# A sparse mixture of experts in 36 tiles of 256 rows, three and a half of them shared by halves, instead of 39 tiles of one expert each

### What is the reference?

```python
gate = (rms_w * (x * rsqrt(mean(x * x) + EPS))) @ wg_W + wg_b + (genre_embed @ gg_W + gg_b)
topk_w, topk_i = top_k(softmax(gate), 2)
cw = sum(one_hot(topk_i, 8) * topk_w[..., None], axis=-2)
h1 = relu(einsum('bsh,ehm->bsem', x, W1) + b1)
h2 = relu(einsum('bsem,emn->bsen', h1, W2) + b2)
out_e = einsum('bsen,enh->bseh', h2, W3) + b3
x = x + einsum('bseh,bse->bsh', out_e, cw)
```

### What does the change do?

An expert's rows are now padded to 128 slots instead of 256. At most 71 halves of 128 slots can then be needed. Slots are laid out as 32 tiles of one expert, three tiles whose two halves may belong to different experts, and a last tile of which only one half is computed: 36 tiles. The halves that fill no tile of an expert stand from the end backwards. In the shared tiles each half has its own weights and parameters: the matmuls of layers 1 and 2 take 128 columns instead of 256, twice as many; ACT's relu, DVE's last operation and POOL's copy of parameters are done by halves; and POOL waits for the first half's addition to the output before it starts the second's. The last tile's layer 3 is done by parts, as soon as each half of the hidden layer is ready. DVE's table computation has other operations (the number of an expert's full tiles by rounding, and the slots beyond them). The constant iota_r, which POOL wrote whole, is now a row of 256 numbers from POOL, spread by ACT; `tokv` and `values` are finished on POOL instead of DVE. The first experts' weight sums stand one batch earlier among PE's one-hot matmuls, and 96 instead of 64 matmuls on unused data stand before the first tile. The six last tiles are unrolled instead of three.

The diff, cut to its core:

```diff
@@ -36,9 +36,15 @@
 KM = M // P
 T = 256
 SUB = T // P
-TILES = (2 * N - E) // T + E
+MOST = (2 * N - E) // P + E
+FULL = 2 * N // T
+PAIRS = (MOST - 2 * FULL + 1) // 2
+TILES = FULL + PAIRS
 COLS = TILES * SUB
-MAXT = N // T
+NAMES = FULL + 2 * PAIRS
 RING = 3
...
-T_FIRST = 2 * N // T // E
+LOOPED = FULL // RING * RING
+assert (TILES - RING) % RING == 0 and TILES - RING >= LOOPED
+LEAST = (2 * N // P - E) // 2
...
-SUMS_BEHIND_BATCH = 4
+SUMS_BEHIND_BATCH = 3
 OUT_PARTS = 8
 BATCH_OF_EXPERTS = 5
 WARM_START = 24
-WARM_TILES = 64
+WARM_TILES = 96
...
-            pool.iota(tokv[:, :], pattern=[[1, J]], base=-N // 2, channel_multiplier=J,
+            link(pool.iota(tokv[:, :], pattern=[[1, J]], base=-N // 2, channel_multiplier=J,
+                           allow_small_or_imprecise_dtypes=True))
+            link(pool.tensor_scalar(tokv[P // 2:P, :], tokv[P // 2:P, :], 1.0, None, ALU.add))
+            pool.tensor_copy(values[:, 0, 0:J], tokv[:, :])
+            pool.tensor_copy(values[:, 0, J:2 * J], tokv[:, :]).then_inc(s_const, 1)
...
+            pool.iota(iota_one[:, :], pattern=[[-1, T]], base=0, channel_multiplier=0,
                       allow_small_or_imprecise_dtypes=True).then_inc(s_iota, 1)
...
@@ -460,29 +503,37 @@
             def copy_columns(to, table, i, signal):
                 pool.tensor_copy(to, table[:, bass.ds(i * SUB, SUB)]).then_inc(signal, 1)
-            def gather(s, rows):
-                for u in range(SUB):
+            def gather(i, s, rows):
+                for u in range(halves_of(i)):
                     pool.indirect_dma_start(
                         out=xg[:, s, u, :], out_offset=None, in_=x,
...
             def copy_parameters(i, s):
-                e = pool.value_load(etile[0:1, bass.ds(i, 1)], min_val=0, max_val=E - 1)
-                pool.tensor_copy(cprm[:, s, :], prm[:, :, :].rearrange("p e c -> p (e c)")
-                                 [:, bass.ds(e * PRM, PRM)]).then_inc(s_prm, 1)
-            def add_rows(i, s):
-                for u in range(SUB):
+                for u in range(halves_of(i) if paired(i) else 1):
+                    e = pool.value_load(etile[0:1, bass.ds(name_at(i, u), 1)], min_val=0, max_val=E - 1)
+                    ins = pool.tensor_copy(parameters_of(i, s, u), prm[:, :, :].rearrange("p e c -> p (e c)")
+                                           [:, bass.ds(e * PRM, PRM)])
+                ins.then_inc(s_prm, 1)
+            def add_rows(i, s, last=False):
+                for u in range(halves_of(i)):
+                    if paired(i) and u:
+                        pool.wait_ge(s_add, (i * SUB + u) * 16)
+                        pool.sem_inc(s_own, 1)
+                    if last:
+                        pool.wait_ge(s_y, 2 * i + 2 + u)
+                        pool.sem_inc(s_own, 1)
                     pool.indirect_dma_start(
                         out=out, out_offset=bass.IndirectOffsetOnAxis(ap=cto[:, s, u:u + 1].bitcast(U32), axis=0),
                         in_=yb[:, s, u, :], in_offset=None, bounds_check=N - 1, oob_is_err=False,
                         compute_op=ALU.add,
                     ).then_inc(s_add, 16)
-            def step(i, s, first=False, late=None, next2=True, next3=True):
+            def step(i, s, first=False, late=None, next2=True, next3=True, last=False):
                 s2 = (s + 2) % RING
                 copy_columns(cto[:, s, :], tab_to, i, s_idx)
                 if next3:
@@ -490,7 +541,7 @@
                     copy_columns(cfrom[:, s, :], tab_from, i + 3, s_idx)
                     pool.wait_ge(s_idx, 2 * i + 2)
...
+            act.activation(iota_r, iota_one[:, :].unsqueeze(2).to_broadcast([P, T, BATCH]), ACT.Copy).then_inc(s_spread, 1)
...
             for q in range(2 * FRONT):
@@ -603,16 +657,21 @@
                 done, signal, to = ((s_l1, s_h1f, h1_32), (s_l2, s_h2f, h2_32))[layer]
                 for b in range(2):
                     act.wait_ge(done, 2 * i + b + 1)
+                    parts, wide = (halves_of(i), P) if paired(i) else (1, T)
                     for a in range(2):
                         m = 2 * b + a
-                        act.activation(to[:, m * T:(m + 1) * T], ps_h[layer][b][:, a * T:(a + 1) * T], ACT.Relu,
-                                       bias=cprm[:, slot, 4 + 4 * layer + m:5 + 4 * layer + m],
-                                       scale=cprm[:, slot, layer:layer + 1]).then_inc(signal, 1)
-            def weigh(i, slot):
-                act.wait_ge(s_y32, i + 2)
+                        for u in range(parts):
+                            prm_u = parameters_of(i, slot, u)
+                            ins = act.activation(to[:, m * T + u * wide:m * T + (u + 1) * wide],
+                                                 ps_h[layer][b][:, a * T + u * wide:a * T + (u + 1) * wide], ACT.Relu,
+                                                 bias=prm_u[:, 4 + 4 * layer + m:5 + 4 * layer + m],
+                                                 scale=prm_u[:, layer:layer + 1])
+                        ins.then_inc(signal, 1)
...
-            link(dve.scalar_tensor_tensor(key, ntile, float(E), rank[:, :], ALU.mult, ALU.add))
+            count = rows(running)[:, :, J - 1]
+            link(dve.tensor_scalar(floors, count, -0.5, FLOOR, ALU.add, ALU.add))
+            dve.tensor_scalar(odd, count, (P - 1) / 2, FLOOR_P, ALU.add, ALU.add)
+            link(dve.scalar_tensor_tensor(key, floors, FLOOR, rank[:, :], ALU.subtract, ALU.add))
+            dve.tensor_scalar(full_rows, floors, FLOOR, None, ALU.subtract)
             link(dve.tensor_tensor(above, key.unsqueeze(1).to_broadcast([P, E, E]),
                                    key.unsqueeze(2).to_broadcast([P, E, E]), ALU.is_gt))
-            dve.tensor_tensor(weighed, above, ntile.unsqueeze(1).to_broadcast([P, E, E]), ALU.mult)
             link(dve.tensor_reduce(rank_of, above, AX.X, ALU.add))
-            dve.tensor_tensor(at_rank, rank_of.unsqueeze(1).to_broadcast([P, E, E]),
-                              i_tile[:, 0:E].unsqueeze(2).to_broadcast([P, E, E]), ALU.is_equal)
-            link(dve.tensor_reduce(first_slot, weighed, AX.X, ALU.add))
-            link(dve.tensor_tensor(at_rank, at_rank, i_tile[:, 0:E].unsqueeze(1).to_broadcast([P, E, E]), ALU.mult))
-            dve.tensor_tensor(tile_end, first_slot, ntile, ALU.add)
+            dve.tensor_tensor(weighed, above, full_rows.unsqueeze(1).to_broadcast([P, E, E]), ALU.mult)
+            link(dve.tensor_tensor(at_rank, rank_of.unsqueeze(1).to_broadcast([P, E, E]),
+                                   i_rank[:, :].unsqueeze(2).to_broadcast([P, E, E]), ALU.is_equal))
+            dve.tensor_reduce(first_slot, weighed, AX.X, ALU.add)
+            link(dve.tensor_tensor(at_rank, at_rank, i_rank[:, :].unsqueeze(1).to_broadcast([P, E, E]), ALU.mult))
             link(dve.tensor_reduce(order_f, at_rank, AX.X, ALU.add))
             dve.tensor_copy(order[:, :], order_f).then_inc(s_order, 1)
-            link(dve.tensor_scalar(first_slot, first_slot, float(T), None, ALU.mult))
+            link(dve.scalar_tensor_tensor(odd, odd, FLOOR_P, full_rows, ALU.subtract, ALU.subtract))
+            dve.tensor_tensor(rows_end, first_slot, full_rows, ALU.add)
+            link(dve.scalar_tensor_tensor(weighed, above, 0.0, odd.unsqueeze(1).to_broadcast([P, E, E]),
+                                          ALU.is_equal, ALU.mult))
+            dve.scalar_tensor_tensor(odd_rank, odd, 1.0 / P, rank_of, ALU.mult, ALU.mult)
+            link(dve.tensor_reduce(half_at, weighed, AX.X, ALU.add))
+            link(dve.tensor_scalar(half_at, half_at, -1.0, float(MOST * P), ALU.mult, ALU.add))
+            link(dve.tensor_tensor(later, half_at, rows_end, ALU.subtract))
             link(dve.tensor_tensor(running, running, ps_behind, ALU.add))
             link(dve.tensor_tensor(je(upto), rows(running).rearrange("p e j -> p j e"), over_j(first_slot), ALU.add))
+            link(dve.tensor_tensor(je(beyond), je(upto), over_j(rows_end), ALU.is_ge))
+            link(dve.tensor_tensor(je(beyond), je(beyond), over_j(later), ALU.mult))
+            link(dve.tensor_tensor(upto, upto, beyond, ALU.add))
             link(dve.tensor_tensor(pairs.rearrange("p (k c) -> p k c", k=2), both.rearrange("p (k c) -> p k c", k=2),
                                    upto.unsqueeze(1).to_broadcast([P, 2, E * J]), ALU.mult))
             link(dve.tensor_reduce(slot_f, pairs.rearrange("p (c e) -> p c e", e=E), AX.X, ALU.add))
@@ -785,13 +850,24 @@
             link(dve.tensor_copy(values[:, 1, :], wt))
             link(dve.tensor_tensor(values[:, 2, :], wt, values[:, 1, :], ALU.subtract))
...
             def weights_at(i):
-                return pe.value_load(etile[0:1, bass.ds(i, 1)], min_val=0, max_val=E - 1) * WE
-            def layer(w, first, chunks, parts, banks, signal):
+                return [pe.value_load(etile[0:1, bass.ds(name_at(i, u), 1)], min_val=0, max_val=E - 1) * WE
```

(111 more changed lines are left out.)

78 lines of the change are left out of this document (49 added, 29 removed).

### What does the profiler show before the change?

How to read it: one execution, slowest core, us unless ns; L and a number is a source line. 1 busy time by engine, 2 the same in 40 slices (tenths; PEclk the granted TensorE clock), 3 DMA queues, 4 the chain that set the end, 5 groups by cost and what they waited for, 6 DMA issues and landing times.

```text
span 517.3 us, 14026 instructions
## 1 busy us (share of the span) xinstructions
PE 474.2 (92%) x4396; PEld 422.8 (82%) x4397; DVE 322.2 (62%) x542; ACT 302.8 (59%) x616; POOL 320.0 (62%) x461
## 2 busy tenths in 40 slices
PE   7608799999999999999999999999999999999981
PEld 6408788998889889889888988989998989889871
DVE  6899646757766567676666685455564556654540
ACT  6406736678677687787767654545545555455440
POOL 7410771677777778777777687665655665645432
PEclk9956889999999999999999999999999999999997
DMA  8939161643634442413243133222231232333000
GB/s 300 357 124 374 42 234 46 172 62 112 143 62 114 143 124 36 62 33 63 55 120 53 33 49 58 57 44 37 47 61 27 41 51 42 49 52 40 3 1 2
DMA packets 20110, 45.59 MB, mean 88 GB/s; under 512 B 5084, under 2 KB 14366, under 8 KB 17886
## 3 DMA queue, kind: packets, MB, share of 16 engines
q0 software_dynamic: 14976, 18.64, 21.5%
q1 hardware_dynamic: 5008, 26.26, 14.0%
q10 hardware_dynamic: 77, 0.04, 0.0%
HBM read 36.52 MB, written 14.42 MB: 98 GB/s over the span
## 4 chain that ended last, share of the span: by engine, by line
PE 53%; POOL 21%; issue 9%; DVE 8%; ACT 4%; POOLq 2%; DMA 2%; ACTq 0%; DVEq 0%
PE bank L984 37%; PE bank L1009 11%; POOL out L479 8%; POOL area L466 3%; POOL bound L417 2%; PE bank L968 2%; ACT area L608 2%; DMA area<-in_x,cfrom 1%; POOL cto L461 1%; DVE area L799 1%; DVE area L843 1%; PE bank L895 1%; ACT w_hi L579 1%; POOL prm L430 1%; DVE area L841 1%
## 5 line engine op out<-in xcount | busy, mean ns | idle before, releaser
L984 PE MATMUL bank<-area,w_hi 128*128 128x256 f16 x1872 | 309.9, 273 | 2.9 <-DVE area L843 2.9
L984 PE MATMUL bank<-area,w_lo 128*128 128x256 f16 x936 | 255.4, 273 | 0.0
L608 ACT ACTIVATE area<-bank,cprm 128x256 f32<-128x256 f32 x312 | 158.3, 559 | 101.3 <-PE bank L984 94.5
L984 PEld LDWEIGHTS bank<-area,w_hi 128*128 x1872 | 182.9, 98 | 25.7 <-issue 4.2
L841 DVE CAST area<-area 128x512 f16<-128x512 f32 x156 | 72.8, 467 | 155.8 <-ACT area L608 154.4
L479 POOL DMA_INDIRECT out<-area,cto x78 | 130.0, 1666 | 44.8 <-issue 39.1
L843 DVE TENSOR_TENSOR area<-area 128x512 f16<-128x512 f32 x156 | 108.4, 695 | 5.4
L1009 PE MATMUL bank<-w_hi,area 128*128 x624 | 108.6, 273 | 2.4 <-DVE area L843 2.4
L466 POOL DMA_INDIRECT area<-in_x,cfrom x72 | 76.1, 1057 | 42.3 <-POOL cfrom L461 31.4
L984 PEld LDWEIGHTS bank<-area,w_lo 128*128 x936 | 91.7, 98 | 10.8
L1009 PE MATMUL bank<-w_lo,area 128*128 x312 | 85.0, 273 | 0.0
(11 more groups left out here) (161 smaller groups left out, 372.6 us busy)
## 6 DMA issues: line engine op xcount, KB each, us to landing
stage<-in_weights SPq DMA_DIRECT2D x10, 1024.0 KB, 5.4
area<-in_x SPq DMA_DIRECT2D x8, 512.0 KB, 7.5
out<-in_x SPq DMA_DIRECT2D x8, 512.0 KB, 13.8
w_lo<-in_weights SPq DMA_DIRECT2D x4, 1024.0 KB, 7.9
w_hi<-in_weights SPq DMA_DIRECT2D x2, 1024.0 KB, 8.9
out<-area,cto POOLq DMA_INDIRECT x78
area<-in_x,cfrom POOLq DMA_INDIRECT x72
prm<-in_b SPq DMA_DIRECT2D x8, 128.0 KB, 7.5
```

The lines of the kernel that those rows point to most:

```text
L608: act.activation(to[:, m * T:(m + 1) * T], ps_h[layer][b][:, a * T:(a + 1) * T], ACT.Relu, bias=cprm[:, slot, 4 + 4 * layer + m:5 + 4 * la ...
L984: ins = nc.tensor.matmul(banks[m // 2][:, (m % 2) * T:(m % 2 + 1) * T], wp[:, bass.ds(w + at_w, P)], xp[:, cols], start=(k == 0 and n == 0 ...
```

### What were the times without the change?

| what | value |
|---|---|
| median of 3 runs | 518.9 us (518.75 to 523.21) |
| the profiled execution, its own time | 519.04 us |
| its span in the profile | 517.3 us |
| mean granted TensorE clock | 0.963 of full speed |
| PE busy | 474.2 us (92%), 4396 instructions |
| DVE busy | 322.2 us (62%) |
| ACT busy | 302.8 us (59%) |
| POOL busy | 320.0 us (62%) |
| first and last matmul group of the tiles | from 67.8 us to 506.5 us |

### What was expected?

TensorE was taken as the limit through the tiles. Three tiles fewer -32.8, half last tile -3.6, narrow matmuls +3.2, stall +1.2, end -3.0, start +1.5: -33.5 us, so 485.4 us, between 480.5 and 490.5.

### Did it help?

New time over old: 0.9668, so faster.

The changed kernel takes 502.49 us (median of 4 runs, 501.47 to 503.06) against 518.83 us before (518.6 to 523.21): a ratio of 0.9668 with a 95% interval from 0.9629 to 0.9706. It is faster by 16 us, half of what was forecast, and lies 12 us above the forecast range. The profiled execution took 502.11 us, its span is 500.4 us.

A forecast was written before the change was run, and what follows sets the result against it.

The forecast's parts named there:

- The saving of three tiles: Through the tiles, TensorE: three tiles fewer at 10.92 us each remove 32.8 us.
- The price of the narrow matmuls: Layers 1 and 2 of the shared tiles: 144 matmuls at 62 ns, 8.9 us against 7.86, 3.2 us more for three.
- its unlikely case: Last three and a half tiles at the lower clock, table's chain at twice its estimate: 527 us; chance of slower 1%.
- The wait for ACT and DVE before layer 3 of tile 34: Only one tile's half of layer 1 covers ACT and DVE there: an estimated TensorE stall of 1.2 us.
- The end: Behind the last hidden matmul, 16.0 us before: smaller last tile takes 5 off, waiting additions give about 2 back, 3 less.
- The start: Before the first tile: first gather 1.5 us later, from a longer table computation less 1.2 us of slack.
- the table's term: DVE's tables at the start: three more passes over 256 elements and small operations add an estimated 2.7 us.

### Why was the prediction wrong?

The prediction was 485.4 us. The main cause of the outcome, 502.5: three tiles fewer did save their 32.8 us, and TensorE's instruction stream gave 15 us of it back in the tiles shared by halves. With all weights' addresses of the last four tiles fixed, which leaves out the choice of their experts, and nothing else changed, the kernel took 487.37 us instead of 502.49.

**The saving of three tiles: right.** A tile of one expert takes 10.92 us before and after.

**The price of the narrow matmuls: the step that failed.** The prediction took 144 matmuls of 128 columns at 62 ns, 8.9 us for the hidden layers of a shared tile, and 3.2 us more for the three tiles together. They came every 79 ns where nothing else intervened and every 86 ns on average. The 62 ns came from matmuls on unused data with fixed addresses (24 in 1.50 us). In the layers each three matmuls share the stream with two register instructions that compute addresses. At 256 columns three matmuls keep the array for 3 x 109 = 327 ns, and this is hidden; at 128 columns they keep it for about 3 x 56 = 168 ns, and the stream needs 238, so it sets the pace at 79 ns and more. With the names of the experts loaded early and one of the two register instructions removed the spacing was 57 ns, with both removed 56. From the difference, 238 - 168, the register instruction that was removed costs at least 70 ns here; this is an estimate, and it takes the instructions' costs as additive. The 62 ns was also misread: 1.50 us runs to the end of the last matmul, which stands 0.22 us in the pipeline, so the matmuls on unused data too start every 56 ns ((1.50 - 0.22) / 23). That error was of the other sign, and small beside the one that mattered.

The Trainium skill, "TensorE: Matmul & The Clock Gate", section "Back-to-back issue gap", gives about 81 ns for each pair of weight load and 128-column matmul in a real kernel and puts it down to both operations. The trace shows 79 to 86 ns in the changed kernel, but 56 ns in the same layers with fixed addresses, so as a limit of the array the 81 ns doesn't hold here, and the measurement decides. By the page's 81 ns a shared tile's hidden layers would have been priced at 11.7 us, an estimate from that page that lies closer to the outcome than the prediction's.

**The loads of names: missed.** The prediction had no term for them. In the changed kernel PE stands 1.30 and 1.33 us in front of a layer 1 with two names, 0.70 in front of one with one name, and 0.52 before layer 2 of tile 34, the last of the three shared tiles. Before the change such a load left no gap among the wide matmuls. With the seven names loaded earlier, in tiles 30 and 31, among wide matmuls, the gaps in the shared tiles went and the kernel took 499.07 us.

**The clock at layer 1 of tile 33: missed.** After the gap of 1.30 us the granted clock was 0.66 of full speed from 442 to 447 us, so it was at the lower of the two levels (1.2 and 2.4 GHz) for most of that stretch, and 48 narrow matmuls took 4.95 us against 4.19 us for the next tile's. After the next gap, 1.33 us, it stayed at 1.00. With the names loaded early, and so without the gap, it was 1.00 there too. The prediction had the clock only in its unlikely case.

**The wait for ACT and DVE before layer 3 of tile 34: hidden, and too small.** The prediction took 1.2 us. In the changed kernel PE waited 0.1 us there, as the slow narrow matmuls of the last tile's layer 1 gave the other engines time. With fixed addresses the wait was 3.1 us. So even the 487.37 us of that kernel, near 485.4, don't bear out every term: its narrow matmuls were cheaper than 62 ns, and its wait was longer than 1.2 us.

The loads and the clock, gone when the names were loaded earlier, were 4.3 us, and the register instructions between the matmuls 11 to 12 us (56.23 us of stretch with the names loaded earlier, 45.18 with one of the two instructions removed besides, 44.66 with all addresses fixed).

The stretch is that from layer 2 of tile 31 to the end of layer 3 of tile 34, and took 60.55 us in the changed kernel. The prediction's own terms give 46.3 for it: 5.24 us of wide layer 2, 456 narrow matmuls at 62 ns (28.3), four layers 3 (10.5), transposes (1.1) and 1.2 for the stall. That is 14.2 us of the miss: the 456 narrow matmuls took 39.2 us, 10.9 more (0.8 of it by the lower clock), and the pauses between the groups 4.1 us, 2.9 more than the stall; the rest is 0.4 us in layers 3 and transposes.

**The end: too much saved.** From the end of layer 3 of the tile before the last it was 21.3 us before the change, the prediction makes it 16.0, and 20.0 were measured. The prediction took 5 us off for the smaller last tile and gave 2 back for additions to the output that wait for each other. Two such additions landed 3.75 and 3.48 us after their starts, ahead of the last one; with one left out the tail was 17.3 us, so the waiting cost 2.7 us, 0.7 more than forecast. And the last addition itself ends the span 8.6 us after it starts, where before it was 6.0, for which there was no term. Of these 2.6 us, 0.9 are its landing (3.7 against 2.7 us): before, all 128 rows of the last addition were padding, and after the change 83 of them were real, by the packets of 1 KB in the trace. That real rows cost this is read from the traces and was not tested by itself. The other 1.6 us are POOL's DRAIN behind it, 4.48 us against 2.85. It was 4.4 to 4.5 us in every kernel with the shared tiles, and its cause stays open. The remaining 0.7 us are the last tile's 48 narrow matmuls of layer 2, 4.1 us instead of 3.0, less 0.4 us that the other operations saved beyond the forecast. Together 4.0 us of the miss.

**The start: right direction, too large.** The prediction put it 1.5 us later: 2.7 us more for the table of slots, less 1.2 us of slack before the first gather. The table was ready 1.6 us later (60.89 against 59.29) and the first gather came 1.4 us later (62.1 against 60.7). That this is near 1.5 is luck: the table's term was 1.1 us too large, and of the slack only 0.2 us was there, as the gather starts 1.0 us behind the table in the changed kernel too, where it waits for nothing else. The matmuls on unused data, 96 instead of 64, kept the clock up before the first tile: PE stood 0.9 us instead of 3.1 us behind them, the granted clock was 1.00 from 66 to 72 us, where it had been 0.50 from 67.8 to 69.4 us, and the first tile's layer 1 took 2.81 us instead of 3.44. This was not tested by itself; the prediction had named up to 1 us for it and left it out of its sum. Layer 2 of tile 0 started at 74.32 us against 73.92, 0.4 us later. This gave 1.1 us back.

The sum: 485.4 + 14.2 + 4.0 - 1.1 = 502.5 us. The terms are read from the profiled execution, which took 502.11 us, so they close within half a microsecond, and that they meet the median to the tenth is chance.

### What carries over to other kernels?

Before matmuls are made narrower, count the register instructions and register loads between them, and take the price of a narrow matmul from one that is addressed in the same way: at 256 columns two address computations in three matmuls were free, at 128 columns they cost 11 us over 456 matmuls. Take a spacing from the starts of matmuls and not from a row's length. Where halves need their own operands, load the names early, among wide matmuls, and share or precompute addresses. Price the tail by itself, wait by wait: 20.0 us stood here behind the last shared tile's layer 3, and additions that must land one after another were 2.7 us of them.

### What did the runs show of the hardware?

- Matmuls of 128 columns with a new weight tile each follow one another every 56 ns with fixed addresses (144 in 8.06 us), as do those on one unchanged tile of unused data (24 in 1.50 us, of which the last one's 0.22 us are pipeline: 56 ns from start to start).
- One register instruction in three such matmuls costs next to nothing (57 ns a matmul), two cost 23 ns a matmul more and upwards (79 ns, 86 on average over a layer 2).
- Two loads of a name into TensorE's registers stop a stream of narrow matmuls for 1.3 us; among wide ones they leave 0.09 to 0.23 us. The Trainium skill, "Advanced Engine Details and Errata", section "Sequencer Loop", says that other engine instructions can be read and queued while a control instruction executes. No run here tests this: in the narrow stream the matmuls behind two loads came 1.3 us later, but they take their addresses from the loaded names.
- An indirect addition of 128 rows of 1 KB, of which 115 were real and the others padding, landed 3.75 us after it started, one with 62 real rows 3.48 us; behind the last one of the kernel before, all padding, POOL went on after 2.7 us.
- The DRAIN on POOL that ends the program took 2.85 us before the change and 4.48 us after it; no run shows why.
